# Blank rows and expert-pair tables: fewer bytes at a time, from ScalarE's queue

**Profiler page.** The page is one execution under the profiler, slowest core; times in us unless marked ns, Lnnn a source line. Parts: engine busy times, 40 slices in busy tenths (PEclk is TensorE's granted clock), DMA queues, the critical chain, the costliest instruction groups (busy, mean ns, idle before and its releaser), DMA issues.

```text
span 1007.2 us, 25100 instructions
## 1 busy us (share of the span) xinstructions
PE 867.6 (86%) x8805; PEld 682.9 (68%) x8805; DVE 729.7 (72%) x1993; ACT 617.3 (61%) x1451; POOL 606.2 (60%) x696
## 2 busy tenths in 40 slices
PE   3788888889899989999999999897507999999996
PEld 2466666667677767777777777676405888888885
DVE  5666755767586888888888888977663677766674
ACT  2455555556476667766766666566215777777774
POOL 5433363333847558767776776586374666666665
PEclk9989888889798999999999999999657999999999
DMA  3555565655455544443453453345312333333320
GB/s 87 116 129 131 132 135 129 128 119 130 121 130 135 144 110 111 117 119 96 107 139 86 107 137 98 86 103 154 89 52 73 90 89 92 90 91 89 83 66 18
DMA packets 104490, 107.15 MB, mean 106 GB/s; under 512 B 15704, under 2 KB 71543, under 8 KB 104368
## 3 DMA queue, kind: packets, MB, share of 16 engines
q1 hardware_dynamic: 74512, 77.66, 32.2%
q0 software_dynamic: 9056, 17.14, 5.4%
q10 hardware_dynamic: 20800, 10.75, 5.3%
HBM read 27.15 MB, written 29.43 MB: 56 GB/s over the span
## 4 chain that ended last, share of the span: by engine, by line
PE 46%; DVE 17%; POOL 8%; SPq 8%; issue 7%; ACT 6%; DMA 6%; ACTq 1%; POOLq 0%
PE bank L1370 8%; SPq L305 7%; PE bank L1359 6%; DMA stack<-max_t 5%; PE bank L1366 4%; PE bank L1145 4%; PE bank L1138 4%; PE bank L1153 3%; POOL placed L479 3%; PE bank L1109 3%; PE bank L1201 3%; PE bank L1156 3%; POOL out_dram L514 2%; PE bank L1111 2%; PE bank L1110 2%
## 5 line engine op out<-in xcount | busy, mean ns | idle before, releaser
L787 DVE TENSOR_REDUCE row_max<-bank 128x8 bf16<-128x1024 f32 x128 | 156.1, 1219 | 80.7 <-PE bank L1138 80.6
L514 POOL DMA_INDIRECT out_dram<-result,rows_in x155 | 152.3, 983 | 90.7 <-issue 75.8
L444 POOL TENSOR_TENSOR rstd<-var_eps,pow_half 128x8 f32<-128x8 f32 (+1 forms) x36 | 55.0, 1528 | 251.1 <-DVE var_eps L758 230.0
L566 ACT ACTIVATE prob<-bank 128x1024 f32<-128x1024 f32 x128 | 131.1, 1024 | 100.9 <-PE bank L1145 100.5
L479 POOL DMA_INDIRECT placed<-payload,row_of x128 | 128.4, 1003 | 36.8 <-issue 36.5
L684 ACT ACTIVATE act_h<-bank,pair_w 128x128 f32<-128x128 f32 x310 | 96.8, 363 | 52.9 <-PE bank L1359 52.9
L539 ACT ACTIVATE qk_parts<-bank 128x512 bf16<-128x512 f32 x128 | 76.6, 598 | 85.7 <-PE bank L1111 83.0
L782 DVE TENSOR_TENSOR qk_parts<-bank,qk_parts 128x512 bf16<-128x512 f32 x128 | 87.6, 684 | 41.3 <-ACT qk_parts L539 33.8
L1145 PE MATMUL bank<-stack 97*128 97x128 bf16 x1024 | 84.2, 229 | 31.3 <-DMA stack<-max_t 31.2
L1370 PE MATMUL bank<-w_pairs,act_h 128*128 x620 | 110.8, 301 | 0.0
L1085 DVE SCALAR_TENSOR_TENSOR half_sum<-bank,rows_in,kept 128x128 f32<-128x128 f32 x155 | 54.3, 351 | 73.8 <-PE bank L1370 72.4
(11 more groups left out here) (154 smaller groups left out, 2032.5 us busy)
## 6 DMA issues: line engine op xcount, KB each, us to landing
stack<-qk_parts SPq DMA_DIRECT2D x384, 128.0 KB
rows_in<-placed SPq DMA_DIRECT2D x155, 66.5 KB, 1.9
placed<-blank ACTq DMA_DIRECT2D x15, 665.0 KB, 7.0
xres<-in_x_dram SPq DMA_DIRECT2D x32, 256.0 KB, 2.7
out_dram<-result,rows_in POOLq DMA_INDIRECT x155
placed<-payload,row_of POOLq DMA_INDIRECT x128, 3.0
w_pairs<-in_L_ffn_w_dram SPq DMA_DIRECT2D x4, 448.0 KB, 5.5
w_pairs<-in_L_ffn_w_dram SPq DMA_DIRECT2D x4, 384.0 KB, 5.4
```

Source lines behind the costliest of these rows:

```text
L514: nc.gpsimd.indirect_dma_start(out_rows, bass.IndirectOffsetOnAxis(ap=rows_in[:, t % RING_IN, NUMBER:ROW].bitcast(I32), axis=0), result[:, ...
L566: nc.scalar.activation(prob[:, c % 2], score_exp, ACT.Exp, scale=SCALE).then_inc(prob_ready, 1)
L787: nc.vector.tensor_reduce(row_max[:, c, :], score_max, AX_X, ALU.max).then_inc(max_done, 1)
```

**Old kernel.**

| | before |
|---|---|
| median of 3 runs | 1011.54 us (1009.37 to 1016.0) |
| the profiled execution | 1008.96 us, span 1007.2 us |
| busy PE / DVE / ACT / POOL | 86% / 72% / 61% / 60% |
| ScalarE's DMA queue (q10) | 20800 packets, 10.75 MB, 5.3% of 16 engines |
| SyncE's DMA queue (q1) | 74512 packets, 77.66 MB, 32.2% of 16 engines |
| TensorE's granted clock | 0.932 over the span; 0.8 to 0.9 in most of the first third, 0.9 or more in nearly all of the middle |
| the chain that ended last | PE 46%, DVE 17%, POOL 8%, SPq 8%, issue 7%, ACT 6%, DMA 6% |

**Computes.**

```python
x = x + attention(_ln_c(x))          # layernorm, Q, K, V, G, softmax over 128, gate, Wo
t = tokens(x)                        # 16384 tokens of 128
n = _ln_t(t)
probs = softmax(n @ router_w.T); rw, re = top_k(probs, 2); rw = rw / rw.sum(-1)
combine = zeros(N, 8).at[arange(N)[:, None], re].set(rw)
out = n
for e in range(8):
    h = gelu(n @ w1[e] + b1[e], approximate=False)
    out = out + combine[:, e:e + 1] * (h @ w2[e] + b2[e])
t = t + out
```

**Patch.** A blank copy writes 5 chunks in place of 10, and each iteration issues one in place of two, so the 31 copies go out in iterations 0 to 30 and not 0 to 7; each waits until all earlier ones have landed. A batch of scatters waits for the blanks that its rows can reach, and no more for all of them. The copies into the pair tables move from SyncE's queue to ScalarE's. For `w1_pairs` one half is loaded per iteration (8 to 21) in place of two halves (8 to 14). For `w2_pairs` four are issued in the middle of iteration 31, and ten at the end of iteration 32, after the last attention output is read.

```diff
--- before.py
+++ after.py
@@ -244,7 +244,7 @@
         STACK_ROWS = 3 * HD + 1
         STACK_DMAS = 3 * QUAD
         EARLY_DMAS = 2
-        BLANK_AT_ONCE = 10
+        BLANK_AT_ONCE = 5
         BLANK_DMAS = -(-CHUNKS // BLANK_AT_ONCE)
         PAIRS_FROM_ITERATION = 8
         PAIR_DMAS = 2 * (EXPERTS - 1)
@@ -310,12 +310,6 @@
                 cut = slice(pair * TOK // 2, (pair + 1) * TOK // 2)
                 sp.wait_ge(ring_act, n)
                 sp.dma_start(stack[3 * HD:STACK_ROWS, g % 2, 0, :, cut], max_t[:, cut]).then_inc(max_in[pair], 16)
-
-            def load_pairs(table, matrices, a, loaded):
-                first, n = pairs_from(a)
-                records = table[:, first * RECORD:(first + n) * RECORD].rearrange("p (k r) -> p k r", r=RECORD)
-                sp.dma_start(records[:, :, 0:P], matrices[:, a:a + 1, :].broadcast_to([P, n, P])).then_inc(loaded, 16)
-                sp.dma_start(records[:, :, P:2 * P], matrices[:, a + 1:EXPERTS, :]).then_inc(loaded, 16)
 
             sp.wait_ge(x_in[0], 16)
             load(2)
@@ -344,16 +338,6 @@
                     place_maxima(g + 1, 0, act_read.of(g, "MT01"))
                 if g + 2 < GROUPS:
                     build_stacks(g + 2, EARLY_DMAS, STACK_DMAS)
-                if 0 <= g - PAIRS_FROM_ITERATION < EXPERTS - 1:
-                    load_pairs(w1_pairs, w1_map, g - PAIRS_FROM_ITERATION, w1_in)
-                if g == GROUPS - 2:
-                    sp.wait_ge(stack_in[0], stacked(GROUPS - 2))
-                    sp.wait_ge(stack_in[1], stacked(GROUPS - 1))
-                    for a in range(2):
-                        load_pairs(w2_pairs, w2_map, a, w2_in)
-                if g == GROUPS - 1:
-                    for a in range(2, EXPERTS - 1):
-                        load_pairs(w2_pairs, w2_map, a, w2_in)
 
             for g in range(GROUPS):
                 iteration(g)
@@ -470,8 +454,9 @@
                 nc.gpsimd.tensor_tensor(tokens, tokens, wide(rstd[:, k, COLS:]), ALU.mult).then_inc(tn_ready, 1)
 
             def place_rows(m):
-                if m == 0:
-                    pool.wait_ge(blank_placed, 16 * BLANK_DMAS)
+                if m == BATCHES[batch_of(m)][0]:
+                    taken = (sum(BATCHES[batch_of(m)]) * COLS * P + CLASSES * (P - 1)) // P
+                    pool.wait_ge(blank_placed, 16 * -(-taken // BLANK_AT_ONCE))
                 pool.wait_ge(row_of_ready, batch_of(m) + 1)
                 pool.wait_ge(fields_sent, batch_of(m) + 1)
                 for c in range(COLS):
@@ -571,12 +556,21 @@
                 act.wait_ge(log_done, COLS * g + c + 1)
                 nc.scalar.activation(denom[:, c % 2], denom[:, c % 2], ACT.Exp, scale=-1.0).then_inc(gate_ready, 1)
 
-            def place_blanks(start):
-                act.wait_ge(consts_ready, 2)
-                for n in range(start, min(start + 2, BLANK_DMAS)):
-                    first, last = n * BLANK_AT_ONCE, min((n + 1) * BLANK_AT_ONCE, CHUNKS)
-                    act.dma_start(placed[first * P:last * P, :].rearrange("(t p) r -> p t r", p=P),
-                                  blank[:, :].unsqueeze(1).broadcast_to([P, last - first, ROW])).then_inc(blank_placed, 16)
+            def place_blanks(n):
+
+                if n == 0:
+                    act.wait_ge(consts_ready, 2)
+                else:
+                    act.wait_ge(blank_placed, 16 * n)
+                first, last = n * BLANK_AT_ONCE, min((n + 1) * BLANK_AT_ONCE, CHUNKS)
+                act.dma_start(placed[first * P:last * P, :].rearrange("(t p) r -> p t r", p=P),
+                              blank[:, :].unsqueeze(1).broadcast_to([P, last - first, ROW])).then_inc(blank_placed, 16)
+
+            def load_pairs(table, matrices, a, side, loaded):
+                first, n = pairs_from(a)
+                records = table[:, first * RECORD:(first + n) * RECORD].rearrange("p (k r) -> p k r", r=RECORD)
+                weights = matrices[:, a + 1:EXPERTS, :] if side else matrices[:, a:a + 1, :].broadcast_to([P, n, P])
+                act.dma_start(records[:, :, side * P:(side + 1) * P], weights).then_inc(loaded, 16)
 
             def first_share(b):
 
@@ -642,14 +636,26 @@
                     send_fields(batch_at(g, 5))
                 if here:
                     exponentials(g, 3)
+                if 0 <= g - PAIRS_FROM_ITERATION < PAIR_DMAS:
+                    load_pairs(w1_pairs, w1_map, *divmod(g - PAIRS_FROM_ITERATION, 2), w1_in)
+                if g == GROUPS - 1:
+                    act.wait_ge(stack_in[0], stacked(GROUPS - 2))
+                    act.wait_ge(stack_in[1], stacked(GROUPS - 1))
+                    for k in range(4):
+                        load_pairs(w2_pairs, w2_map, *divmod(k, 2), w2_in)
                 if next1:
                     project_v("V1", g + 1, count("V1"))
                     project_gate("G1", g + 1, count("G1"))
                     maxima("MT01", 0, count("MT01"))
                 if here:
                     gates(g, 2)
-                if 2 * g < BLANK_DMAS:
-                    place_blanks(2 * g)
+                if g < BLANK_DMAS:
+                    place_blanks(g)
+                if g == GROUPS:
+                    act.wait_ge(ring_dve, dve_read.of(GROUPS, "O"))
+                    for a in range(2, EXPERTS - 1):
+                        for side in range(2):
+                            load_pairs(w2_pairs, w2_map, a, side, w2_in)
 
             input_hi(0, filled.prologue("XT'"))
             for item in ("Q0'", "K1'", "K0'"):
```

**After the run.** The kernel now needs 4.3% less time.

| | before | after |
|---|---|---|
| median | 1012.84 us (4 runs, 1009.37 to 1016.0) | 968.12 us (4 runs, 967.19 to 974.95) |
| the profiled execution | 1008.96 us, span 1007.2 us | 968.5 us, span 966.7 us |
| busy PE / DVE / ACT / POOL | 86% / 72% / 61% / 60% | 88% / 76% / 64% / 63% |
| granted clock over the span | 0.932 | 0.951 |

The ratio is 0.9574, with a 95% interval of 0.9519 to 0.9629: faster by 4.3%. The predicted 995 us with a range of 981 to 1,009 is missed; the gain is over twice the forecast one. Medians in this document are of all executions of a kernel; the ratios leave out the few that ran in a slower state, so a ratio can differ a little from the quotient of two medians.

What follows compares the result with a forecast made beforehand. It took attention iterations to be paced by TensorE and the short maxima copies behind the stack copies. The sum was 1011.5 - 28 - 5 + 12 + 4, about 995 us, with a range of 981 to 1,009 us.

Steps and rivals of the forecast that it cites:

- the early iterations' gain: Attention iterations with blanks: cutting 1,330 KB to 332.5 KB saves 3.5 us each, 28 us over eight iterations.
- the late iterations' loss: Iterations 8 to 30: a blank copy beside the stack copies costs 0.5 us in each of 23, 12 us.
- one iteration without a blank: Early attention loop: the iteration with no blank or pair load before it still took 22.1 us (max_t at 230.27 and 252.40).
- The later pace of 20.2 us: Later attention loop: SyncE's x loads at 476.19 and 496.42 gave 20.2 us, against 24.8 us early.
- the slower case: Late iterations lose 1.5 us each, TensorE's clock drops, early gain halves: about 1,036 us; slower by over 1% had 0.11.
- The pair tables, put at 5 us back: w1 pair loads, one copy in each of fourteen iterations: of about 9 us cost, 5 us comes back.
- The end, put at 4 us of loss: End of attention: ten w2 issues on ScalarE reach past the next token copy, four precede a gate; 4 us lost.
- these waits do not bind: GpSimd's smaller waits for blanks: claimed never to bind, with no term in the sum.

**Why the prediction was wrong.**

**The direction and the place were right, the size was not.** 995 us was forecast and 968.12 measured: 17 us of gain expected, 44.7 found between the medians. Against the traces the early iterations' gain was put 11.6 us too low, that of the pair tables some 9 us too low, and the late iterations' loss some 4 us too high.

**The main cause** is the amount of blank rows that each early iteration carried. In iterations 0 to 7 of the kernel before, 1,330 KB of blanks each (997.5 in the last) were issued beside the stack copies and the copies of maxima, and TensorE waited 18.4 us for maxima between 54 and 230 us, against 0.5 us after the change. With the blank copies changed alone (332.5 KB in each of 31 iterations) and the pair tables left where they were, the kernel took 978.12 us beside 1014.37 before: 36 us. In the traces the first eight iterations, counted from one of SyncE's loads of x to another, fall from 195.6 to 156.0 us. The average of 61% busy DMA engines hides where it happens: just as the maxima's copy went out, between 182 and 192 us, the engines' share read 1.00 to 1.23. Smaller transfers did not bring the gain: 1,330 KB in four small copies an iteration gave 998.78 us, beside 1003.56 us for the old two large ones with the same pair tables. The mechanism was another one there, as TensorE's waits for maxima were gone, and it waited 26.2 us for `t_lo` instead, whose activation stood behind 4 us of issuing on ScalarE; what small transfers would bring with the issuing out of ScalarE's way was not tried. Another point in the iteration brought little: moved to either of two earlier points the two large copies gave ratios of 0.9932 and 0.9898 to before, where the old point had 0.9874, and in the traces at most a third of the early gain; each time another copy of maxima, or the same one, stood behind them (4 KB took up to 8.44 us in one case and 5.12 us in the other). The Trainium skill (DMA: Bandwidth & Descriptors, section Issuing engines are not separate DMA queues) says that transfers started by different engines run on the same 16 DMA engines and interleave. By that rule it does not help that the blanks are on ScalarE's queue and the maxima on SyncE's, and these traces agree: with two large blank copies under way on ScalarE's queue SyncE's ten stack issues took 9.72 us, and with one small one 6.65 us.

**The step that failed: the early iterations' share, put at 3.5 us each (28 us in all).** It was 39.6 us in the traces, 4.95 us each. The prediction lowered its estimate because "one iteration without a blank" still took 22.1 us. That reading was wrong: the iteration was counted from a maxima's copy issued at 230.27 us, and the last two blank copies were issued from 230.58 to 233.2 us, right behind it. It was an iteration with blanks, and its ten stack issues took 9.20 us, as in the others. The later pace of 20.2 us was a single iteration too, and those around it took 18 to 21 us. A fair pace without that burden, 19.4 us from the stretch of iterations 15 to 27 (232.9 us for twelve), was in the same trace; eight iterations at it are 155 us, and the kernel after took 156.0 (that it comes so close is in part luck, as one of the eight also does the biases' setup and takes 24.9 us).

**The clock was named only for the slower case.** TensorE's matmuls took 867.6 us before and 846.0 after for the same work. Of the 40.5 us between the two spans, up to 21.6 are therefore matmuls that ran at the higher clock because TensorE no longer stood waiting. This is no term beside the early iterations' share but a part of it: the forecast took that share from whole iterations (24.8 us against 20.2), in which the slower matmuls are contained. With the early blanks the granted clock was 0.87 from 54 to 230 us, without them 0.98. The Trainium skill (TensorE: Matmul & The Clock Gate, section Part 1: The HAM clock gate (the "warmup" mystery)) says that the clock follows how busy TensorE has lately been, with 1.2 GHz when idle and 2.4 GHz when busy; the traces agree, with a granted share of 0.50 right after a standstill of 4.01 us and 1.00 before it, in the run with the blanks moved behind the first gates.

**The pair tables, put at 5 us back, gave more.** Moved alone they took 10.8 us off (1003.56 us beside 1014.37; ratio 0.9874, interval 0.9795 to 0.9953), with the loss at the end already in it; in the traces iterations 8 to 15 fell from 149.6 to 135.3 us. With the blanks changed and the pair tables not, that stretch kept 151.5 us. The forecast priced them by their kilobytes, at the blanks' 3.5 us for 1,330 KB, and let about half of that come back. It did not look at their place: SyncE issued them between the ten stack copies and the maxima's copy (at 259.96 and 260.60 us, with the maxima at 261.46), and that copy then took 6.24 us on the chain. Whether the order on SyncE's queue cost more or the two copies at once was not tried apart.

**The late iterations, put at 12 us of loss, cost two thirds of it, and not evenly.** The forecast had 0.5 us in each of 23 (8 to 30). In the trace after, eleven of the twelve iterations from 15 to 27 are as long as before within 0.8 us, and one takes 26.6 us where it took 20.2: right ahead of it stands a wait for maxima of 1.63 us, then matmuls at half speed and another wait of 2.49 us. The stretch cost 7.8 us here, 4.2 us with the blanks alone (one iteration of 23.4 us), 5.3 us with the w2 copies moved back, and nothing (232.7 us) where the blanks ended with iteration 15. In the kernel after no such loss is to be seen from 8 to 15. Why these iterations and not others was not tried.

**The end, put at 4 us of loss, came near it.** The stretch after iteration 27 grew by 4.7 us. The four issues held back a gate and the ten the next token copy, as forecast: from the last `prob` to the last token copy it took 21.65 us after the change, 18.74 before and 18.74 again with the w2 copies put back on SyncE, so 2.9 us. That kernel took 966.45 us, 1.7 us less than the kernel after, which was not measured beside it. GpSimd waited 2.1 us in all for blanks, none of it on the chain, which bears out that these waits do not bind.

**Half of the way costs little.** One copy of 665 KB an iteration gave 977.59 us. Per early iteration, 0.8 us more than with a quarter of the blanks, where the full amount cost 4.95 us more. So the cost is not in proportion to the amount, as the forecast for the late iterations had assumed. The likely reading is that it comes once the copies no longer fit ahead of the next maxima: TensorE's waits for them from 54 to 230 us were 0.5, 5.5 and 18.4 us at the three amounts. The blanks' 155 x 128 = 19,840 rows are nearly all of ScalarE's queue before (20,800 packets, 5.3% of 16 engines over 1007.2 us, or 53 us); by that an eighth of them is an estimated 6.4 us of all engines in an iteration of 24.5 us, in which the engines were busy 61% of the time. The average left room; the room did not lie where the maxima's copies are.

**What to carry to other kernels.**

Bulk writes that nothing needs soon are spread so thin that they fit into the gaps between short copies that an engine waits for; how busy the DMA engines are on average doesn't tell whether they fit, and splitting the same amount into smaller transfers or issuing it elsewhere in the loop helped little here, and four issues in a row moved the wait to ScalarE. Before an iteration is taken as the one without a cost, look at which transfers were issued right behind its start. When a wait of TensorE goes, count the matmuls that then run at the higher clock too: here that was up to half of the gain. A pace taken from whole iterations has it in it already, and is read from several of them.

**What was not expected of the hardware.**

Issuing transfers holds the issuing engine once others are under way: four blank copies of 332.5 KB in a row held ScalarE 4.08 us, one alone 0.37 us; SyncE's stack issues went from 0.60 to 1.66 us each. And a copy of 4 KB behind large ones took 4.67, 5.12, 6.59 and once 8.44 us to land, against 1.83 us for the first of all, issued before any blank.
